# A gather-bound graph kernel: the target sums ahead of the one-hot products

## The chip, the cores and the metric

The kernel runs on one core of a Trainium2 chip. The metric is the device time of one execution in microseconds (us), lower is better. Three executions of the kernel before took 3038.53, 3026.66 and 3038.05 us: the median is 3038.05. The engines are called PE (TensorE, matrix products; PEld is its load of stationary operands), DVE (VectorE), ACT (ScalarE), POOL (GpSimd) and SP (SyncE, which only issues DMAs here); PEq, POOLq and so on are the engines' sequencers.

## The reference

A graph of 6250 nodes with 96 features each and 106250 edges (two directions of 50000 pairs, and the self loops), sorted by target. Two graph layers, each behind a layer norm and a relu, and each added to its input:

```python
# first model: a message for each edge, from both ends and the edge's features
message = _mlp(concatenate([x[row], x[col], edge_feat]), W_msg, ...)
x = x + segment_sum(message, col) + node_feat
# second model: twice a convolution with symmetric normalization
def gcn_conv(x, row, col, ew, W, b):
    h = x @ W
    deg = segment_sum(ew, col) + 1.0
    dinv = where(deg > 0, rsqrt(deg), 0.0)
    norm = dinv[row] * ew * dinv[col]
    agg = segment_sum(h[row] * norm[:, None], col)
    return agg + h * (dinv * dinv)[:, None] + b
h = relu(gcn_conv(h, ..., W1, b1))
h = relu(gcn_conv(h, ..., W2, b2))
x = x + h
```

What matters here is the line `segment_sum(h[row] * norm[:, None], col)`: for each edge the row of its source is fetched, weighted, and added to the row of its target. The kernel does it twice, once for each convolution. These two passes are what the change touches.

## The kernel before

The edges lie in tiles of 128, a tile to an SBUF column of 128 partitions; TQ = 4 tiles make a *group* of 512 edges, 16 groups a *turn*, and 13 turns (NIT) a *pass*. The class `GcnPass` writes one pass; `between_phase` runs the first of them (layer 0) behind the end of the first model, and `second_phase` the second (layer 1) after the rows of the first convolution are mixed and stored. A pass does two things for each group.

**Fetching the sources.** For 14 of a turn's 16 groups, POOL gathers the rows of the 512 sources from the table in HBM, with one indirect DMA for each tile (line 1280), four a group and 56 a turn, into the SBUF tile `gathered`, which holds one turn. The semaphore `ring[q]` counts the landed tiles of group q. Ahead of each chunk of four groups POOL waits until ACT has staged the sources' numbers (line 1327) and until PE has used what the chunk overwrites (`seg_done`). The two *hot* groups, 14 and 15, are not gathered: PE makes their rows by products with one-hot blocks. All 49 blocks of 128 nodes, split into three bf16 parts (`parts`), stay in SBUF; for each block and each of the four tiles PE multiplies a one-hot matrix [node, edge] with the parts (line 1374), so that over the 49 blocks four PSUM banks (2 to 5) fill up with the 512 rows. Seven blocks make a *batch* of 28 products, and batch i stands next to gathered group i: batches 0 to 6 make hot group 14, batches 7 to 13 hot group 15. DVE builds the one-hot matrices of a batch by seven compares of the sources' numbers with the node numbers (`build`, line 1415), alternately into two buffers, `work` for even batches and `hot_more` for odd ones; it may build batch i once batch i - 2 has been multiplied (`blocks_used`). When seven batches are through, DVE sums the three parts of each tile out of PSUM into `gathered` (`move`, line 1424, four reduces), and only then may the next batch open the banks anew (`rows_moved`).

**Adding to the targets.** The targets of a group lie in a window of W = 42 consecutive nodes. DVE makes the *one-hot rows* [edge, target], times the edge's weight (`spread`, lines 1431 and 1435). PE multiplies the four tiles of rows with them into PSUM bank 0 or 1 (`sums`, line 1389), and DVE adds the window to the running `aggT` (`add_sums`, line 1456). The address of a window is a register that DVE's sequencer loads first.

The order of a turn is written out by hand: `ORDER` is 0 to 7, 14, 8 to 13, 15, so hot group 14 is summed behind group 7 and hot group 15 last. PE walks through it with batch i ahead of the sums of group i. DVE works one group ahead: `turn` calls `prepare(s + 1)`, that is the build and the one-hot rows of the next group and, behind group 7 and at the end, `move`; then it calls `add_sums(s)`. `prepare` of the place with group 14 holds no build, since hot groups have no batch. PE's, ACT's and POOL's loops run over the 13 turns; DVE's runs over 12, and the last turn is written out behind it.

Of the kernel before, what the change touches and what calls it, by code (L numbers as in the profile page):

```python
# [81 lines left out]
def nth(n):  # L82

    return n + 1 + CREDIT
# [819 lines left out]
def window_base(eng, k, n):  # L904

    return eng.value_load(k.base_int[0:1, ds(n, 1)], min_val=0, max_val=N)


def turns_of_quads(eng, step):

    with eng.Fori(0, NIT - 1) as it:
        step(it, False)
    step(NIT - 1, True)
# [336 lines left out]
class GcnPass:  # L1250
# [110 lines left out]
    def tensor(self, pe):  # L1361
        k = self.k
        pe.sem_inc(self.seg_done, CREDIT)

        def blocks(it, i):

            h = i // PER_HOT
            pe.wait_ge(self.blocks_built, it * NGQ + i + 1)
            for b in range(BATCH):
                block = i % PER_HOT * BATCH + b  # L1370
                for j in range(TQ):
                    if block == 0:
                        pe.wait_ge(self.rows_moved, nth((it * HOT + h) * TQ + j - TQ))
                    ins = pe.matmul(k.bank[2 + j][:, 0:NS * D], k.hot_blocks[i % 2][:, b, j * P:(j + 1) * P],  # L1374
                                    k.parts[:, block, :, :].rearrange("p s d -> p (s d)"),
                                    start=(block == 0), stop=(block == NB - 1))
            ins.then_inc(self.blocks_used, 1)

        def sums(it, s):
            n = it * QR + s  # L1380
            q = self.order[s]
            if q in self.quads:
                pe.wait_ge(self.ring[q], it * (16 * TQ) + 16 * TQ)
            else:
                pe.wait_ge(self.rows_moved, nth((it * HOT + q - NGQ) * TQ + TQ - 1))
            pe.wait_ge(self.onehot_done, nth(n))
            pe.wait_ge(self.sum_done, nth(n - 2))
            for j in range(TQ):
                ins = pe.matmul(k.bank[s % 2][0:D, 0:W], k.gathered[:, q * TQ + j, :], k.pass_onehot[:, s % 2, j, :],  # L1389
                                start=(j == 0), stop=(j == TQ - 1))  # L1390
            ins.then_inc(self.seg_done, 1)

        if self.hot:
            self.own_rows(pe)
            pe.wait_ge(self.own_done, NG)
            pe.wait_ge(self.parts_ready, NG)
        with pe.Fori(0, NIT) as it:
            for s in range(QR):
                if self.hot and self.order[s] in self.quads:
                    blocks(it, self.order[s])  # L1400
                sums(it, s)

    def vector(self, dve):
        k = self.k
        for s in (self.sum_done, self.onehot_done, self.pick_done, self.blocks_used, self.rows_moved):
            dve.sem_inc(s, CREDIT)

        def build(it, i):
            h = i // PER_HOT
            dve.wait_ge(self.blocks_used, nth(it * NGQ + i - 2))  # L1410
            if i % PER_HOT == 0:
                dve.wait_ge(self.src_turned, it * HOT + h + 1)
            for b in range(BATCH):
                block = i % PER_HOT * BATCH + b
                ins = dve.tensor_scalar(k.hot_blocks[i % 2][:, b, :], k.src_rows[:, h, :], k.node_cols[:, block:block + 1],  # L1415
                                        None, ALU.is_equal)
            ins.then_inc(self.blocks_built, 1)

        def move(it, h):

            dve.wait_ge(self.blocks_used, nth(it * NGQ + (h + 1) * PER_HOT - 1))
            for j in range(TQ):
                parts = k.bank[2 + j][:, 0:NS * D].rearrange("p (s d) -> p d s", s=NS)
                dve.tensor_reduce(k.gathered[:, (NGQ + h) * TQ + j, :], parts, AX.X, ALU.add).then_inc(self.rows_moved, 1)

        def spread(it, s):
            n = it * QR + s
            row = it * QR + self.order[s]
            dve.wait_ge(self.seg_done, nth(n - 2))
            hot = k.pass_onehot[:, s % 2, :, :]  # L1430
            dve.tensor_tensor(hot, k.iota[:, :].unsqueeze(1).broadcast_to([P, TQ, W]),
                              k.rel_cols[:, ds(row, 1), :].rearrange("p a j -> p (a j)").unsqueeze(2)
                              .broadcast_to([P, TQ, W]), ALU.is_equal).then_inc(self.pick_done, 1)
            dve.wait_ge(self.pick_done, nth(n))
            dve.tensor_tensor(hot, hot, k.weight_cols[:, ds(row * TQ, TQ)].unsqueeze(2).broadcast_to([P, TQ, W]),  # L1435
                              ALU.mult)\
               .then_inc(self.onehot_done, 1)

        def prepare(it, s):
            it, s = it + s // QR, s % QR  # L1440
            q = self.order[s]
            if self.hot and q in self.quads:
                build(it, q)
            spread(it, s)
            if self.hot and q == PER_HOT:
                move(it, 0)
            if self.hot and s == QR - 1:
                move(it, 1)

        def add_sums(it, s):  # L1450
            n = it * QR + s
            base = window_base(dve, k, it * QR + self.order[s])
            dve.wait_ge(self.seg_done, nth(n))
            dve.wait_ge(self.sum_done, nth(n - 1))
            window = k.aggT[0:D, ds(base, W)]
            dve.tensor_tensor(window, window, k.bank[s % 2][0:D, 0:W], ALU.add).then_inc(self.sum_done, 1)  # L1456

        if self.hot:
            for g in range(NG + 1):
                if g < NG:  # L1460
                    dve.wait_ge(self.part0_done, g + 1)
                    rows = rows_in_bank(k, g)
                    dve.tensor_tensor(rows, rows, part_of_rows(k, g, 0), ALU.subtract).then_inc(self.rest_done, 1)
                if g > 0:
                    dve.wait_ge(self.part1_done, g)
                    dve.tensor_tensor(part_of_rows(k, g - 1, 2), rows_in_bank(k, g - 1), part_of_rows(k, g - 1, 1),
                                      ALU.subtract).then_inc(self.parts_ready, 1)
            dve.wait_ge(self.own_done, NG)

        def turn(it, last):  # L1470
            for s in range(QR):
                if not last or s + 1 < QR:
                    prepare(it, s + 1)
                add_sums(it, s)

        prepare(0, 0)
        turns_of_quads(dve, turn)

# [5 lines left out]
def rows_in_bank(k, g):  # L1484
    n = len(group(g))
    return part_bank(k, g)[:, 0:n * D].rearrange("p (t d) -> p t d", t=n)


def part_of_rows(k, g, s):
    t = group(g)  # L1490
    return k.parts[:, t[0]:t[-1] + 1, s, :]
# [369 lines left out]
```

## Time and profile before

One execution was profiled: its span from the first to the last instruction is 3029.7 us, its time 3031.4 us.

| engine | busy us | share of the span | instructions |
|---|---|---|---|
| PE | 2674.6 | 88% | 20859 |
| PEld | 2132.4 | 70% | 20859 |
| DVE | 2011.9 | 66% | 6629 |
| ACT | 667.7 | 22% | 1356 |
| POOL | 2172.5 | 72% | 2299 |

The two passes of the second model take the stretch from about 1130 us to 3000 us, with about 30 us between them. A busy engine is one with an instruction under way; POOL's time of issuing an instruction, some 0.3 us ahead of each gather, is not counted as busy, so that a POOL that goes from one gather to the next without a pause shows 75% and not 100%. The page's idle column tells how long an engine sat before the instructions of a line and what ended that; "issue" means that nothing the profile shows held it up. In a timeline each line is a run of like instructions of one engine.

### The profile page before, as it was taken

Reading aid. Unit: us, or ns where it says so; the run is one execution under the profiler, and the core shown is the slowest. Engines: PE = TensorE matmul, PEld = TensorE weight load, DVE = VectorE, ACT = ScalarE, POOL = GpSimd, SP = SyncE. Lnnn points to the kernel's source line nnn. Section 1 sums busy time; section 2 is a strip of 40 time slices with the busy share of each in tenths; the row PEclk is TensorE's granted clock in tenths of the full one; section 3 lists DMA queues with packets and bytes.
Section 4 is the critical chain, followed back from the end, with each engine's and each line's share of the span. In section 5 each row is a group of like instructions: output and inputs, shape, how many; then the busy total and the mean of one; then the engine's idle time right before and its main releaser. Section 6 shows DMA issues by size and latency. Waiting matters only on the chain. (4 is left out here: it accounts for less than half of the span.)

```text
span 3029.7 us, 67042 instructions
## 1 busy us (share of the span) xinstructions
PE 2674.6 (88%) x20859; PEld 2132.4 (70%) x20859; DVE 2011.9 (66%) x6629; ACT 667.7 (22%) x1356; POOL 2172.5 (72%) x2299
## 2 busy tenths in 40 slices
PE   5687699999999979888999899988998998889998
PEld 4422588888888867777777777777777777677776
DVE  5599367777777766666666666666666666666666
ACT  3397244444444442100000000003000000000000
POOL 4777777777777717777777777774777777777774
PEclk7555799999999969999999999997999999999998
DMA  6444444444444422222222222222222222222222
GB/s 162 126 126 123 114 114 113 106 114 114 106 114 114 106 56 48 46 47 47 46 47 46 49 49 47 47 43 70 51 46 47 46 46 47 50 47 47 47 46 55
DMA packets 167771, 220.67 MB, mean 73 GB/s; under 512 B 101034, under 2 KB 109454, under 8 KB 167406
## 3 DMA queue, kind: packets, MB, share of 16 engines
q0 software_dynamic: 73840, 120.91, 19.2%
q1 hardware_dynamic: 93582, 97.36, 10.9%
q14 instruction: 209, 1.71, 0.2%
q8 instruction: 28, 0.46, 0.1%
q10 hardware_dynamic: 112, 0.22, 0.0%
HBM read 192.10 MB, written 26.22 MB: 72 GB/s over the span
## 5 line engine op out<-in xcount | busy, mean ns | idle before, releaser
L1280 POOL DMA_INDIRECT gathered<-gather_tab,src_stage x1456 | 1388.5, 954 | 533.9 <-issue 531.8
L1374 PE MATMUL bank<-work 128*128 128x288 bf16 x5096 | 729.0, 306 | 89.7 <-DVE work L1415 89.7
L1374 PEld LDWEIGHTS bank<-work 128*128 128x128 bf16 x5096 | 527.1, 106 | 252.6 <-DVE work L1415 49.7
L1374 PE MATMUL bank<-work,hot_more 128*128 128x288 bf16 x5096 | 670.0, 288 | 33.2 <-DVE hot_more L1415 30.5
L950 POOL DMA_INDIRECT gathered<-gather_tab,src_stage x585 | 561.9, 960 | 179.1 <-issue 176.0
L1374 PEld LDWEIGHTS bank<-work,hot_more 128*128 128x128 bf16 x5096 | 498.2, 100 | 164.1 <-DVE hot_more L1415 32.6
L1415 DVE TENSOR_SCALAR hot_more<-src_rows,node_cols 128x512 bf16<-128x512 int16 x1274 | 397.4, 381 | 71.2 <-issue 58.3
L1327 ACT COPY src_stage<-src_cols 128x16 int32 (+1 forms) x104 | 21.2, 204 | 1730.7 <-DMA gathered<-gather_tab,src_stage 1730.7
L1415 DVE TENSOR_SCALAR work<-src_rows,node_cols 128x512 bf16<-128x512 int16 x1274 | 393.1, 378 | 0.7
L1389 PEld LDWEIGHTS bank<-work,gathered 128*96 128x96 f32 x3328 | 323.4, 164 | 87.0 <-issue 59.1
L1389 PE MATMUL bank<-work,gathered 128*96 128x42 f32 x3328 | 333.4, 252 | 54.6 <-DMA gathered<-gather_tab,src_stage 38.2
L1456 DVE TENSOR_TENSOR aggT<-aggT,bank 96x42 f32 x416 | 80.7, 194 | 447.6 <-PE bank L1389 387.9
L1026 PE MATMUL bank<-w3e,work 128*128 128x96 f32 x1664 | 290.3, 301 | 0.0
L1026 PEld LDWEIGHTS bank<-w3e,work 128*128 128x128 f32 x1664 | 261.5, 198 | 19.6 <-issue 1.9
L846 POOL DMA_INDIRECT gathered<-gather_tab,src_stage x208 | 202.0, 971 | 69.9 <-issue 59.4
L1025 PE MATMUL bank<-work 127*128 127x96 bf16 x832 | 175.6, 211 | 22.0 <-DMA work<-p_tab 15.9
L1036 PE MATMUL bank<-work 128*98 128x42 f32 x1664 | 177.3, 258 | 19.6 <-ACT work L1110 9.2
L1036 PEld LDWEIGHTS bank<-work 128*98 128x98 f32 x1664 | 167.2, 170 | 35.7 <-issue 22.6
L1110 ACT ACTIVATE work<-work 128x384 f32<-128x384 f32 x208 | 109.2, 525 | 297.9 <-DVE work L1175 297.0
L1435 DVE TENSOR_TENSOR work<-work,weight_cols 128x168 f32<-128x168 f32 x416 | 138.9, 334 | 48.2
L1085 ACT ACTIVATE work<-bank,wpack 96x512 f32<-96x512 f32 x208 | 140.3, 674 | 51.9 <-PE bank L1007 50.9
L1048 PE MATMUL bank<-nodes,hot_more 128*128 128x288 bf16 x1092 | 145.3, 290 | 3.8 <-DVE hot_more L1201 2.1
(187 smaller groups left out, 2653.2 us busy)
## 6 DMA issues: line engine op xcount, KB each, us to landing
gathered<-gather_tab,src_stage POOLq DMA_INDIRECT x2249, 2.5
work<-rel_tab SPq DMA_DIRECT2D x52, 512.0 KB
work<-edge_tab SPq DMA_DIRECT2D x104, 144.0 KB
far<-in_src_by_quad SPq DMA_DIRECT2D x56, 256.0 KB, 3.4
stash_tab<-gathered POOLq DMA_DIRECT2D x13, 768.0 KB, 3.6
gathered<-stash_tab SPq DMA_DIRECT2D x13, 768.0 KB
gather_tab<-rows SPq DMA_DIRECT2D x36, 192.0 KB
work<-p_tab SPq DMA_DIRECT2D x208, 23.6 KB
```

Of the source, the lines that this page charges most:

```text
L846: pool.indirect_dma_start(k.gathered[:, t, :], None, k.gather_tab, bass.IndirectOffsetOnAxis(ap=k.src_stage[:, t:t + 1], axis=0)).then_inc ...
L950: pool.indirect_dma_start(k.gathered[:, t, :], None, k.gather_tab, bass.IndirectOffsetOnAxis(ap=k.src_stage[:, t:t + 1], axis=0))\
L1025: pe.matmul(out, k.onehotT[0:KW, q % 2, e], k.p2w[0:KW, slot, :], start=True, stop=False)
L1026: ins = pe.matmul(out, k.edgeT[:, q % 2, e], k.w3e[:, :], start=False, stop=True)
L1036: ins = pe.matmul(k.bank[4][0:D + 2, 0:W], k.msg[:, q % 2, j, 0:D + 2], k.onehot[:, q % 2, j, :], start=(j == 0), stop=(j == TQ - 1))
L1048: ins = pe.matmul(k.bank[LATE_BANKS[j]][:, 0:NS * D], k.late_blocks[i % 2][:, b, j * P:(j + 1) * P], k.first_parts[:, block, :, :].rearran ...
L1085: act.activation(k.edgeT[0:D, q % 2, :], k.bank[0][0:D, :], ACT.Relu, bias=col(k, "L0_gnn_b_edge")).then_inc(self.edge_relu, 1)
L1280: pool.indirect_dma_start(k.gathered[:, t, :], None, k.gather_tab, bass.IndirectOffsetOnAxis(ap=k.src_stage[:, t:t + 1], axis=0))\
L1374: ins = pe.matmul(k.bank[2 + j][:, 0:NS * D], k.hot_blocks[i % 2][:, b, j * P:(j + 1) * P], k.parts[:, block, :, :].rearrange("p s d -> p ...
L1389: ins = pe.matmul(k.bank[s % 2][0:D, 0:W], k.gathered[:, q * TQ + j, :], k.pass_onehot[:, s % 2, j, :], start=(j == 0), stop=(j == TQ - 1))
L1415: ins = dve.tensor_scalar(k.hot_blocks[i % 2][:, b, :], k.src_rows[:, h, :], k.node_cols[:, block:block + 1], None, ALU.is_equal)
L1435: dve.tensor_tensor(hot, hot, k.weight_cols[:, ds(row * TQ, TQ)].unsqueeze(2).broadcast_to([P, TQ, W]), ALU.mult)\
```

## The change

On PE the target sums of a group stand ahead of the batch of the same number, and on DVE the one-hot rows stand ahead of the build. Nothing else changes.

```diff
         with pe.Fori(0, NIT) as it:
             for s in range(QR):
+                sums(it, s)
                 if self.hot and self.order[s] in self.quads:
                     blocks(it, self.order[s])
-                sums(it, s)
...
         def prepare(it, s):
             it, s = it + s // QR, s % QR
             q = self.order[s]
+            spread(it, s)
             if self.hot and q in self.quads:
                 build(it, q)
-            spread(it, s)
             if self.hot and q == PER_HOT:
                 move(it, 0)
             if self.hot and s == QR - 1:
                 move(it, 1)
```

PE's order in a turn was batch 0, sums 0, batch 1, sums 1 ... batch 7, sums 7, sums 14, batch 8, sums 8 ... batch 13, sums 13, sums 15. It becomes sums 0, batch 0 ... sums 7, batch 7, sums 14, sums 8, batch 8 ... sums 13, batch 13, sums 15. `prepare(0)` ahead of the first turn changes in the same way.

## Rows read from the trace of the kernel before

**Rows 1.** Groups by line, 1100 to 3030: busy, mean ns; idle before, releaser
```profile
L1280 POOL DMA_INDIRECT gathered<-gather_tab,src_stage x1456 | 1388.5, 954 | 533.9 <-issue 531.8 <-PE bank L1389 1.8 <-DMA gathered<-gather_tab,src_stage 0.3
...
L1435 DVE TENSOR_TENSOR work<-work,weight_cols 128x168 f32<-128x168 f32 x416 | 138.9, 334 | 48.2
L1431 DVE TENSOR_TENSOR work<-iota,rel_cols 128x168 f32<-128x168 f32 x416 | 137.7, 331 | 0.0
```

**Rows 2.** Waits, 1100 to 3030: us in total, times, longest
```profile
PE bank L1374 <- DVE work L1415: 89.7, 52, 5.0
...
PE bank L1389 <- DMA gathered<-gather_tab,src_stage: 38.2, 58, 0.9
```

**Rows 3.** Timeline of POOL, both passes' ends: start, length, instruction, idle before
```profile
1133.03 0.94 POOL L1280 DMA_INDIRECT gathered<-gather_tab,src_stage  x1 [58.90 <-issue]
...
1134.28 0.94 POOL L1280 DMA_INDIRECT gathered<-gather_tab,src_stage  x1 [0.30 <-issue]
...
2047.01 0.94 POOL L1280 DMA_INDIRECT gathered<-gather_tab,src_stage  x1 [0.30 <-issue]
2079.89 0.94 POOL L1280 DMA_INDIRECT gathered<-gather_tab,src_stage  x1 [31.94 <-issue]
...
2995.65 0.94 POOL L1280 DMA_INDIRECT gathered<-gather_tab,src_stage  x1 [0.30 <-issue]
```

**Rows 4.** Timeline, end of the first pass: batch 13, its reduces, sums 13 and 15
```profile
2045.48 3.60 PE L1374 MATMUL bank<-work,hot_more 128*128 128x288 bf16 x28
...
2049.12 1.55 DVE L1424 TENSOR_REDUCE gathered<-bank 128x96 f32<-128x288 f32 x4 [2.53 <-PE bank L1374]
...
2049.78 0.84 PE L1389 MATMUL bank<-work,gathered 128*96 128x42 f32 x8 [0.70 <-DMA gathered<-gather_tab,src_stage]
...
2050.91 0.84 PE L1389 MATMUL bank<-work,gathered 128*96 128x42 f32 x8 [0.28 <-DVE gathered L1424]
```

**Rows 5.** Timeline, end of the second pass: sums 15
```profile
2999.50 0.84 PE L1389 MATMUL bank<-work,gathered 128*96 128x42 f32 x8 [0.24 <-DVE gathered L1424]
```

**Rows 6.** Timeline of PE: the first batch of a pass, then one batch two turns running
```profile
1149.73 5.45 PE L1374 MATMUL bank<-work 128*128 128x288 bf16 x28 [4.90 <-DVE work L1415]
...
2412.13 5.28 PE L1374 MATMUL bank<-work 128*128 128x288 bf16 x28 [1.72 <-DVE work L1415]
...
2480.66 5.28 PE L1374 MATMUL bank<-work 128*128 128x288 bf16 x28 [1.73 <-DVE work L1415]
```

**Rows 7.** Timeline, the middle of a turn: batch 8 built and multiplied
```profile
1529.80 2.20 DVE L1415 TENSOR_SCALAR work<-src_rows,node_cols 128x512 bf16<-128x512 int16 x7
...
1532.06 5.28 PE L1374 MATMUL bank<-work 128*128 128x288 bf16 x28 [1.83 <-DVE work L1415]
```

**Rows 8.** Timeline, the end of a turn: reduces, builds 0 and 1, a gather, batch 1
```profile
2161.73 1.55 DVE L1424 TENSOR_REDUCE gathered<-bank 128x96 f32<-128x288 f32 x4 [2.38 <-PE bank L1374]
...
2163.30 1.92 DVE L1415 TENSOR_SCALAR work<-src_rows,node_cols 128x512 bf16<-128x512 int16 x7
...
2163.75 1.58 POOL L1280 DMA_INDIRECT gathered<-gather_tab,src_stage  x1 [0.30 <-issue]
...
2170.53 2.08 DVE L1415 TENSOR_SCALAR hot_more<-src_rows,node_cols 128x512 bf16<-128x512 int16 x7 [3.51 <-issue]
...
2172.68 3.60 PE L1374 MATMUL bank<-work,hot_more 128*128 128x288 bf16 x28 [3.08 <-DVE hot_more L1415]
```

**Rows 9.** Timeline, start of the second pass: a build behind one-hot rows, a gather
```profile
2098.49 2.06 DVE L1415 TENSOR_SCALAR hot_more<-src_rows,node_cols 128x512 bf16<-128x512 int16 x7
2098.61 1.03 POOL L1280 DMA_INDIRECT gathered<-gather_tab,src_stage  x1 [0.30 <-issue]
```

**Rows 10.** Timeline of PE waiting for gathers, then windows: busy, granted clock, DMA share, GB/s
```profile
1763.97 0.84 PE L1389 MATMUL bank<-work,gathered 128*96 128x42 f32 x8 [0.78 <-DMA gathered<-gather_tab,src_stage]
1764.64 3.60 PE L1374 MATMUL bank<-work,hot_more 128*128 128x288 bf16 x28
...
1760.00:1765.00 5.00, 4.22 (x38) 1.00 0.19 39
```

## The prediction

> **What bounds the kernel now.** I read the groups of instructions by line first, over the two passes of the second model alone (from 1100 us to the end). GpSimd's gathers are 1456 instructions, two passes of 728, which is 13 turns of 56; each is busy 954 ns on average with some 0.3 us before it, and of their 533.9 us of idle time only 1.8 us was ended by TensorE [rows 1]. The reader is to see there that GpSimd is never held: what lies between two gathers is its own issue, and one of 58.9 us ahead of the first pass [rows 3]. Second, GpSimd's timeline at both ends of each pass: the first pass runs from 1133.03 to 2047.01, the second from 2079.89 to 2995.65, so 913.98 and 915.76 us for 727 steps each, when two neighbours lie 1.25 us apart (1133.03 to 1134.28), which would make 908.8 [rows 3]. The queue of gathers runs flat through both passes, at 70.0 us a turn (56 x 1.25), and loses 12 us in all to stretched ones (5.2 + 7.0).
>
> Third, the waits. TensorE waits 89.7 us for the even batches' one-hot blocks, 52 times, that is twice a turn, and 38.2 us for gathers, 58 times [rows 2]. The first number is what the change can touch. Whether it is worth anything depends on the fourth view, the timeline of all engines at the end of a pass: the last gather is issued at 2047.01, group 13's sums start at 2049.78 when it has landed, and the last sums (group 15) at 2050.91, for 0.84 us, to 2051.75; batch 13 had been multiplied from 2045.48 on, while the gather was under way [rows 3, 4]. The second pass ends alike: last gather 2995.65, last sums 2999.50, 3.85 us later against 3.90 [rows 3, 5]. So GpSimd sets the time, and TensorE adds a tail of under 5 us after it.
>
> TensorE is close behind, though. It starts late in each pass (1149.73, against 1133.03 for the first gather), and while it has that to catch up, one of its turns takes 68.5 us (2412.13 to 2480.66, the same batch of two turns) against GpSimd's 70.0 [rows 3, 6].
>
> **The change, part by part.** Nothing is added or removed: as many products, sums, compares and one-hot rows are issued, no DMA is moved, and GpSimd's, ScalarE's and SyncE's programs keep their order. Only two pairs trade places on TensorE and on VectorE.
>
> *Middle of a turn, batch 8.* Now VectorE adds group 7's sums only after batch 7, and builds batch 8 behind that: the compares run from 1529.80, 2.20 us, and TensorE's products wait for them 1.83 us, until 1532.06; those products then take 5.28 us [rows 7] where a batch elsewhere takes 3.60 [rows 10]. Afterwards group 7's sums come ahead of batch 7, so batch 8's compares run beside batch 7's products, and the wait shrinks by 0 to 1.83 us; what is late then is VectorE itself, which still has batch 6's reduces, two groups' one-hot rows and two additions ahead of that build. I take half, 0.9 us a turn.
>
> *End of a turn.* Group 15's sums lose their cover: they wait for the reduces of batch 13, and group 13's sums used to lie between. Behind it VectorE's loop goes round, with 3.51 us of issue before batch 1's compares (to 2170.53), and TensorE waits 3.08 us for them (to 2172.68) [rows 8]. The change puts the one-hot rows of group 1, 331 + 334 ns [rows 1], between that gap and the compares: 0.7 us more on this chain. TensorE's turn becomes 68.5 - 0.9 + 0.7 = 68.3, with 67.4 to 69.2 as its ends.
>
> Both are hidden: a turn of 68.3 lies under GpSimd's 70.0, and the time TensorE saves becomes waiting for gathers. Such waits do not cost it its clock by the rows: group after group waits about 0.8 us (sums at 1763.97), the granted clock of 1760 to 1765 is 1.00, 2.4 GHz, and the next batch takes 3.60 us [rows 10].
>
> *End of a pass.* Here nothing hides the order. Batch 13 now waits in TensorE's queue behind group 13's sums, and these wait for the last gather. With T as the start of those sums: the products start at T + 0.67 (1763.97 to 1764.64 [rows 10]); the first reduce follows 3.64 us after a batch's start (2045.48 to 2049.12), the four reduces take 1.55, and the last sums start 0.24 behind them (2050.67 to 2050.91) [rows 4]. That is T + 6.10, against T + 1.13 now (2049.78 to 2050.91): 4.97 us a pass. The first pass's end holds back the second phase and its gathers, so both count: 9.9 us. With both batches at 5.28 us it would be 13.3.
>
> *Start of a pass.* Group 0's sums wait for its gathers ahead of batch 0. TensorE has the turns behind to catch this up in, and GpSimd does not wait for it: 0. If that cover were gone, the 3.6 us of one batch a pass.
>
> *GpSimd's own pace.* The new order puts the build right behind the one-hot rows, and makes it start on the end of a batch. When TensorE waits for gathers, that end is tied to them: a build would start 2.77 + 0.67 + 3.64 = 7.08 us after a gather's start, and a later one starts at 6 x 1.25 = 7.50, 0.42 into it. A gather 0.45 into a build that ran through in 1.92 us took 1.58 us instead of 0.94 [rows 8]; one 0.12 into a build that followed one-hot rows directly, as all will, took 1.03 [rows 9]. So the ends are -12 us (no stretched gather left, the loss above) and, once in each of 14 x 26 = 364 groups, 0.09 x 364 = +33 or 0.64 x 364 = +233 us. I go by [rows 9], the nearer case, and by the some 4 groups of a turn in which TensorE would wait for gathers: 26 x 4 x 0.09 = 9 us, about the 12 lost today. Net 0.
>
> The Trainium skill's GPSIMD Engine Reference, section 1 (Specifications), speaks against the change here: GpSimd shares its SBUF interfaces with VectorE, and contends with VectorE's instructions that read two SBUF inputs or run in a two-port mode. By that rule one-hot rows (two SBUF inputs) and compares form one longer stretch of contention, and the time would be that of the first rival; [rows 8, 9] agree that gathers stretch beside compares, by 0.64 and 0.09 us, but the mean of 954 ns against the ordinary 0.94 says that most gathers do not [rows 1, 3].
>
> **The sum.** +9.9 us. Against the profiled execution (span 3029.7, time 3031.4) this makes 3041.3; the median of the three runs lies 6.65 above that execution, at 3038.05, and from it I forecast 3048. The three runs themselves differ by 12 us.
>
> **Rivals.**
> *Gathers stretch.* If a gather in every group is caught at the phase worked out above, +33 us on top of the tail, 3081; half of that, 3064. It decides from 5 us on, where it takes the time over the half per cent. For it: the phase of 0.42 lies beside rows that stretch. Against: the phase slides while TensorE catches up, since its step a group is shorter than the gathers'. Ran-through builds in each group (+233, 3281) I take as very unlikely.
> *TensorE becomes the bound.* If nothing is won in the middle, and the end of a turn costs 0.7 and one more slow batch (5.28 - 3.60 = 1.68), its turn is 70.9. It decides from (2051.75 - 1149.73) / 13 = 69.4 on, the pace that just ends with the gathers now [rows 4, 6]; 13 x 1.5 x 2 = +39, 3077. Against: the middle's wait has a clear cause that the change removes.
> *The waits are worth something.* If the 12 us of stretched gathers go, because no build follows the four reduces as closely any more as the one of [rows 8] does (reduces from 2161.73, 1.55 us), the time is 3048 - 12 = 3036, not slower than before. Against: GpSimd isn't held by anything that the change touches.
> *The tail is hidden.* If the end of the pass waited for something else by 5 us, 3038. Nothing in [rows 4, 5] shows such a thing.
>
> **How the numbers follow.** The forecast has 0.55 (its own range, with the run's spread, 3038 to 3062); stretched gathers 0.14; TensorE as the bound 0.08; fewer stretched ones 0.13; hidden tail 0.10. What a measurement can tell from no change is about 0.5%, 15 us, so slower means over 3053. Slower: both slow rivals, 0.22, and the upper fifth of the forecast, 0.11. Faster, below 3023: only the far end of the fewer-stretched case, 0.04. The range goes from 3030 to 3075.
>
> **What would show it.** Right: GpSimd's passes again 914 to 916 us long; last sums of each pass 8 to 9 us after the last gather; no wait of about 1.8 us ahead of batch 8; TensorE waiting longer in total for gathers than 38.2 us; group 15's sums waiting for reduces every turn. Wrong: a mean gather well over 954 ns (first rival), or GpSimd waiting for TensorE's sums by tens of us (second).

## The result, and the profile after

The changed kernel takes 3041.05 us (median of 20 runs) beside 3033.34 us for the kernel before (20 runs on the same chips): a ratio of 1.0029, with a 95% interval of 1.0018 to 1.0040. Times 3033 that is 8.8 us more (5.5 to 12.1), where the prediction's sum was 9.9. By the half per cent that it set as the bound, this is no change. As a time the forecast was 3048 us, 7.0 too high; 4.7 of that is its base, the median of three runs (3038.05), where the twenty have 3033.34.

The profiled execution has a span of 3042.8 us against 3029.7, 13.1 more, of which not all is the change. The timeline of the kernel after, at both ends of both passes (start, length, engine, instruction, idle before):

```profile
1138.36 0.94 POOL L1280 DMA_INDIRECT gathered<-gather_tab,src_stage  x1 [62.37 <-issue]
...
2052.57 0.95 POOL L1280 DMA_INDIRECT gathered<-gather_tab,src_stage  x1 [0.30 <-issue]
2055.29 0.84 PE L1389 MATMUL bank<-work,gathered 128*96 128x42 f32 x8 [0.74 <-DMA gathered<-gather_tab,src_stage]
2055.96 3.60 PE L1374 MATMUL bank<-work,hot_more 128*128 128x288 bf16 x28
2059.60 1.55 DVE L1424 TENSOR_REDUCE gathered<-bank 128x96 f32<-128x288 f32 x4 [7.24 <-PE bank L1374]
2061.39 0.84 PE L1389 MATMUL bank<-work,gathered 128*96 128x42 f32 x8 [1.83 <-DVE aggT L1456]
...
2090.82 0.94 POOL L1280 DMA_INDIRECT gathered<-gather_tab,src_stage  x1 [37.30 <-issue]
...
3004.18 0.94 POOL L1280 DMA_INDIRECT gathered<-gather_tab,src_stage  x1 [0.30 <-issue]
...
3013.00 0.84 PE L1389 MATMUL bank<-work,gathered 128*96 128x42 f32 x8 [1.83 <-DVE aggT L1456]
```

Beside [rows 3 to 5] the 13.1 us come apart like this. The first gather of the first pass starts 5.33 us later (1138.36 - 1133.03), in a part that the change doesn't touch; executions of the one kernel before lie between 3020.6 and 3045.7. The first pass is 914.21 us long (before: 913.98), the second 913.36 (before: 915.76), so both together 2.2 us shorter. Between the passes, last gather to first gather, there are 38.25 us against 32.88, which is 5.37 more; from the last gather of the second pass to the end there are 38.62 against 34.05, 4.57 more. These two are the change: the last sums start 8.82 us after the last gather in both passes, against 3.90 and 3.85. One sees why in the five rows in the middle: sums 13 (2055.29) wait for the gather, batch 13 (2055.96) stands behind them in the queue, then come the reduces (2059.60), and only then sums 15 (2061.39). In [rows 4] the batch starts at 2045.48, ahead of the gather's landing.

Second view, the groups by line from 1100 us to the end (count, then busy and mean ns of one, then idle before and what ended it):

```profile
L1280 POOL DMA_INDIRECT gathered<-gather_tab,src_stage x1456 | 1386.4, 952 | 542.8 <-issue 539.1 <-PE bank L1389 2.4 <-DMA gathered<-gather_tab,src_stage 1.2
L1374 PE MATMUL bank<-work 128*128 128x288 bf16 x5096 | 709.0, 301 | 30.1 <-DVE work L1415 30.1
L1374 PE MATMUL bank<-work,hot_more 128*128 128x288 bf16 x5096 | 658.1, 286 | 0.8
```

GpSimd is held no more than in [rows 1], and its mean gather has gone from 954 to 952 ns. Third view, the waits of the same kernel (us in total, times, longest):

```profile
PE bank L1389 <- DMA gathered<-gather_tab,src_stage: 106.5, 160, 1.1
PE bank L1389 <- DVE aggT L1456: 52.9, 33, 1.9
PE bank L1374 <- DVE work L1415: 30.1, 27, 1.4
```

Beside [rows 2] TensorE waits 59.6 us less for the even batches (89.7 to 30.1) and 68.3 us more for gathers (38.2 to 106.5): what it won it waits off at the next landing.

### The profile page after: what moved, and what is told of

Same layout as the page of the kernel before. It is cut to its first block and busy times, and to the rows that moved or that the text cites. A ratio compares the mean times of both kernels' runs of the same rounds, so it can differ in the third digit from the quotient of the medians.

```text
span 3042.8 us, 67044 instructions
## 1 busy us (share of the span) xinstructions
PE 2676.0 (88%) x20859; PEld 2125.2 (70%) x20859; DVE 1987.9 (65%) x6629; ACT 668.4 (22%) x1356; POOL 2170.9 (71%) x2299
## 5 line engine op out<-in xcount | busy, mean ns | idle before, releaser
L1374 PE MATMUL bank<-work 128*128 128x288 bf16 x5096 | 709.0, 301 | 30.1 <-DVE work L1415 30.1
L1374 PE MATMUL bank<-work,hot_more 128*128 128x288 bf16 x5096 | 658.1, 286 | 0.8
L1389 PE MATMUL bank<-work,gathered 128*96 128x42 f32 x3328 | 344.7, 256 | 167.3 <-DMA gathered<-gather_tab,src_stage 106.5
L1424 DVE TENSOR_REDUCE gathered<-bank 128x96 f32<-128x288 f32 x208 | 80.7, 451 | 237.9 <-PE bank L1374 237.9
L1036 PE MATMUL bank<-work 128*98 128x42 f32 x1664 | 179.2, 259 | 20.1 <-ACT work L1110 10.4
L1431 DVE TENSOR_TENSOR work<-iota,rel_cols 128x168 f32<-128x168 f32 x416 | 133.8, 322 | 51.0 <-issue 51.0
```

The source lines that it names most:

```text
L1036: ins = pe.matmul(k.bank[4][0:D + 2, 0:W], k.msg[:, q % 2, j, 0:D + 2], k.onehot[:, q % 2, j, :], start=(j == 0), stop=(j == TQ - 1))
```

## The experiments

Eleven kernels; ratios are to the kernel before on the same chip, in brackets the 95% interval. A *pass* is counted from its first gather's start to its last, a *tail* from there to the start of the last sums. The theory was that GpSimd sets the length of the passes and that the tail is the whole price; the rivals were that it is paid in stretched gathers, or by a TensorE that had become the bound.

**1. TensorE's half alone.** The kernel before, with sums ahead of batches on TensorE only:

```diff
             for s in range(QR):
+                sums(it, s)
                 if self.hot and self.order[s] in self.quads:
                     blocks(it, self.order[s])
-                sums(it, s)
```

> The kernel before with TensorE's order alone changed (sums ahead of the batch); VectorE still builds a batch ahead of the one-hot rows. Tail theory (all of the time comes from batch 13 standing behind the last sums of a pass): last sums 8.8 us after the last gather in both passes, against 3.9, so +9 to +10 us, ratio 1.003, passes of gathers 913 to 916 us. Pace theory (the time comes from VectorE's new order, by stretched gathers): ratio 1.000. Batch 8's wait of 1.8 us in the middle of a turn should be gone here already, since VectorE may add group 7's sums ahead of batch 7; if the wait of some 3 us for batch 1 behind the turn's end is gone too, it was TensorE's order that removed it, if not, VectorE's.

Measured: 1.0100 (1.0082 to 1.0118), some 30 us (five runs, of which the profiled one was the slowest), tails 8.86 us, passes 921.84 and 933.0. The tail is as expected, but the passes are 25 us longer than before. Half of the change costs over three times what the whole does, which neither theory had. The timeline of this kernel at the end of a turn shows the place:

```profile
2606.22 1.55 DVE L1424 TENSOR_REDUCE gathered<-bank 128x96 f32<-128x288 f32 x4 [5.73 <-PE bank L1374]
2607.68 0.19 DVE L1456 TENSOR_TENSOR aggT<-aggT,bank 96x42 f32 x1
2607.79 1.92 DVE L1415 TENSOR_SCALAR work<-src_rows,node_cols 128x512 bf16<-128x512 int16 x7
2607.93 2.84 POOL L1280 DMA_INDIRECT gathered<-gather_tab,src_stage  x1 [0.30 <-issue]
...
2609.62 0.32 DVE L1431 TENSOR_TENSOR work<-iota,rel_cols 128x168 f32<-128x168 f32 x1
```

Build 0 follows the reduces and an addition with no wait between and runs through in 1.92 us; a gather issued 0.14 us into it takes 2.84 us instead of 0.94. It is the case of the first part of [rows 8], dearer. 18 builds of this kernel ran through in 1.92 us, against 10 before and none after; 20 gathers took 1.12 us or more, and lost 29.6 us.

**2. VectorE's half alone.** The kernel before, with the one-hot rows ahead of the build on VectorE only:

```diff
             q = self.order[s]
+            spread(it, s)
             if self.hot and q in self.quads:
                 build(it, q)
-            spread(it, s)
```

> The kernel before with VectorE's order alone changed (one-hot rows ahead of the build); TensorE multiplies a batch ahead of the sums, as before. Tail theory: last sums again 3.9 us after the last gather, ratio 1.000 with nothing over 0.2%. Pace theory: +9 us, ratio 1.003, and a mean gather over 954 ns. Batch 8's wait should grow from 1.83 to about 2.6 us, by the two one-hot rows of 0.33 us each and the step between them that now stand ahead of the compares.

Measured: 1.0008 (0.9993 to 1.0024), tails 3.86 and 3.82, passes 916.14 and 915.41. Its waits:

```profile
PE bank L1374 <- DVE work L1415: 131.4, 52, 5.6
...
PE bank L1389 <- DMA gathered<-gather_tab,src_stage: 5.8, 9, 0.8
```

TensorE waits longer for even batches (131.4 us against 89.7 in [rows 2]; 2.79 us ahead of batch 8, where 1.83 stood in [rows 7]), and hardly waits for gathers any more (5.8 against 38.2). It has nearly used up its reserve, and the time still doesn't move.

**3. The tail put back.** The kernel after, but in the second half of a turn (batches 8 to 13) the batch stands ahead of the sums again:

```diff
             for s in range(QR):
+                batch = self.hot and self.order[s] in self.quads
+                if batch and self.order[s] > PER_HOT:
+                    blocks(it, self.order[s])
                 sums(it, s)
-                if self.hot and self.order[s] in self.quads:
+                if batch and self.order[s] <= PER_HOT:
                     blocks(it, self.order[s])
```

> The changed kernel, with TensorE's batches 8 to 13 put back ahead of the sums of their group; batches 0 to 7 stay behind. Tail theory: the end of a pass is that of the kernel before, last sums 3.9 us after the last gather, ratio to before 1.000 (9 us less than the changed kernel), though TensorE no longer waits 1.8 us for batch 8 in the middle of each turn (26 x 1.8 = 47 us that then show as waits for gathers). If TensorE's waits set the time, ratio under 0.99. Pace theory: 1.003 as with the full change.

Measured: 1.0005 (0.9990 to 1.0020), passes 916.51 and 916.07. The end of its second pass:

```profile
3003.63 3.60 PE L1374 MATMUL bank<-work,hot_more 128*128 128x288 bf16 x28
...
3005.15 0.94 POOL L1280 DMA_INDIRECT gathered<-gather_tab,src_stage  x1 [0.30 <-issue]
...
3007.90 0.84 PE L1389 MATMUL bank<-work,gathered 128*96 128x42 f32 x8 [0.67 <-DMA gathered<-gather_tab,src_stage]
3009.06 0.84 PE L1389 MATMUL bank<-work,gathered 128*96 128x42 f32 x8 [0.31 <-DVE gathered L1427]
```

The batch runs beside the last gather again, the tail is 3.91 us, and the loss is gone to within what the interval tells. Between the passes, last gather to first gather, there are 33.45 us again (38.25 in the kernel after, 32.88 before), while the passes themselves are no shorter. That the order at the pass's end carries the price is shown.

**4. Fewer products.** The kernel after with 12 of the 28 products of each batch left out (the odd blocks of each batch aren't multiplied):

```diff
             for b in range(BATCH):
                 block = i % PER_HOT * BATCH + b
+                if b % 2:
+                    continue
                 for j in range(TQ):
```

> The changed kernel with 12 of each batch's 28 products left out (blocks 1, 3 and 5 of the seven), so the hot rows are not whole; VectorE builds all blocks as before. If GpSimd sets the time (tail theory), the passes of gathers stay at 913 to 916 us and only the tail shortens, by 12 x 0.12 = 1.5 us a pass: -3 us against the changed kernel, about +6 against before. If TensorE set it, 14 x 1.5 = 21 us of each turn of 70 would go: over 200 us less.

Measured: 1.0036 (1.0021 to 1.0050), passes 913.26 and 912.85, tails 8.97 and 8.64. In the windows of the passes (us, then busy time and instructions of PE, PEld, DVE, ACT and POOL, TensorE's granted clock, DMA share, GB/s) the kernel after shows

```profile
1160.00:2040.00 880.00, 787.19 (x6578) 630.28 (x6575) 558.50 (x1947) 36.88 (x123) 666.72 (x700) 0.97 0.22 47
```

and the one with fewer products

```profile
1160.00:2040.00 880.00, 648.93 (x4432) 481.13 (x4430) 568.44 (x1944) 37.08 (x124) 666.68 (x701) 0.82 0.23 47
```

TensorE is busy 138 us less, GpSimd makes 701 gathers where it made 700, and the passes are within 1 us: TensorE does not set their length, and that rival falls. The tail was to be shorter by the products left out, and was not, since the granted clock fell to 0.82 on average. At full clock, 2.4 GHz (1.00 granted between 2040 and 2045), a batch of 16 products takes 2.13 us here (2040.25); the last of the first pass takes 3.57 us, with 0.66 granted on average between 2050 and 2055. Behind the second pass 2.63 us of TensorE's sequencer's issue ahead of the output products, which the kernel after lacks, stand in the time too.

**5 and 6. What the change is worth to TensorE.** Both kernels with three of a group's four gathers, the fourth tile's rows left as they are, so that GpSimd has 42 gathers a turn and TensorE sets the pace:

```diff
                 for t in range(quads[0] * TQ, (quads[-1] + 1) * TQ):
+                    if t % TQ == TQ - 1:
+                        continue
...
-                pe.wait_ge(self.ring[q], it * (16 * TQ) + 16 * TQ)
+                pe.wait_ge(self.ring[q], it * (16 * (TQ - 1)) + 16 * (TQ - 1))
```

> The kernel before with three gathers a group instead of four (the fourth tile of each gathered group keeps old rows), so GpSimd needs 42 x 1.25 = 52.5 us a turn and TensorE or VectorE sets the pace. By the rows of before, TensorE's turn while it catches up is 68.5 us: 13 turns from the first batch make 890 us instead of 902, so some 12 us less a pass, 25 us less in all than the kernel before. This is the base for the next run.

> The changed kernel with three gathers a group instead of four (the fourth tile keeps old rows). It measures what the change does to TensorE's own turn, which the gathers hide otherwise. By the prediction's step (0.9 us won in the middle, 0.7 lost at the end) a turn is 68.3 us against 68.5: within 10 us of the run before it, 26 x 0.2 = 5 us less, and the tail (4.9 x 2) is not to be seen, since the last gather is long there. By the changed kernel's trace, where both waits behind the reduces are shorter, a turn is 65 to 66 us: 26 x 3 = 78 us less than the run before it.

Measured: 2980.31 us for the order of before, 2908.13 for the order of after (ratios 0.9823, 0.9790 to 0.9857, and 0.9585, 0.9551 to 0.9620). The groups by line of the order of before:

```profile
L1282 POOL DMA_INDIRECT gathered<-gather_tab,src_stage x1092 | 1078.0, 987 | 745.6 <-issue 448.6 <-PE bank L1391 296.1 <-DMA gathered<-gather_tab,src_stage 0.6
...
L1376 PE MATMUL bank<-work 128*128 128x288 bf16 x5096 | 706.2, 300 | 77.0 <-DVE work L1417 77.0
L1376 PE MATMUL bank<-work,hot_more 128*128 128x288 bf16 x5096 | 679.5, 290 | 45.4 <-DVE hot_more L1417 40.1
```

and of the order of after:

```profile
L1376 PE MATMUL bank<-work 128*128 128x288 bf16 x5096 | 709.0, 301 | 24.8 <-DVE work L1417 24.7
L1376 PE MATMUL bank<-work,hot_more 128*128 128x288 bf16 x5096 | 669.3, 286 | 5.3
```

GpSimd now waits 296.1 us for TensorE's sums (1.8 in [rows 1]), so TensorE's turn is what is timed. The new order takes 72.2 us out of 26 turns, 2.8 us each, tails paid; the waits for one-hot blocks fall from 117.1 us to 24.7 for the even batches and at most 5.3 for the odd ones. In the kernel as it stands this gain lies behind the gathers.

**7. One pass only.** The new order on both engines for the first pass, the old one for the second:

```diff
+                batch = self.hot and self.order[s] in self.quads
+                if batch and self.layer == 1:
+                    blocks(it, self.order[s])
                 sums(it, s)
-                if self.hot and self.order[s] in self.quads:
+                if batch and self.layer == 0:
                     blocks(it, self.order[s])
...
-            spread(it, s)
+            if self.layer == 0:
+                spread(it, s)
             if self.hot and q in self.quads:
                 build(it, q)
+            if self.layer != 0:
+                spread(it, s)
```

> The change in the first of the two passes alone; the second pass has the order of the kernel before on both engines. Tail theory: one tail of 8.8 and one of 3.9 us, +4.9 us, ratio 1.0016. If the first pass's longer tail were taken up by what lies between the passes, ratio 1.000; if the second pass cost nothing, 1.003.

Measured: 1.0020 (1.0005 to 1.0035), tails 8.79 and 3.90, passes 913.9 and 916.95. The price lies with the pass that has the order, once for each; the ratio alone could not tell one tail from two.

**8 and 9. Build 0 and the one-hot rows.** These ask why half of the change costs more than the whole. Number 8 is the kernel after, but at the end of a turn alone the build goes first again; number 9 is number 1 with the one-hot rows first there, which as a diff to the kernel after is the same lines with the conditions exchanged:

```diff
-            spread(it, s)
+            if q != 0:                # number 9: q == 0
+                spread(it, s)
             if self.hot and q in self.quads:
                 build(it, q)
+            if q == 0:                # number 9: q != 0
+                spread(it, s)
```

> The changed kernel, but at one place of a turn (group 0, behind the reduces of the turn before) the build stands ahead of the one-hot rows again. Run-through theory: a build right behind the reduces and an addition that waits for nothing runs through its seven compares in 1.92 us, and a gather issued in it takes 2.7 to 2.9 us; so 1.9 us a turn are lost in most turns, as with TensorE's half alone (20 long gathers, 30 us), ratio to before 1.010 to 1.018. Rival (each build of a turn has its part in the gathers' stretching, VectorE's order as a whole counts): ratio 1.003, as the full change, and no more than a few gathers over 1.12 us.

> TensorE's half of the change with VectorE's new order at that one place alone (group 0: one-hot rows ahead of the build; all other groups build first, as before). Run-through theory: the long gathers go, both passes of gathers fall back to 913 to 917 us from 922 and 933, only the two tails of 4.9 us stay: ratio 1.003. Rival (VectorE's order as a whole): ratio stays near 1.010.

Measured: number 8 1.0118 (1.0100 to 1.0136; four runs, of which the profiled one was the fastest), passes 914.36 and 934.58, 15 gathers of 1.12 us or more that lose 23.9 us, and 13 builds that ran through in 1.92 us. Its timeline:

```profile
2597.41 1.92 DVE L1415 TENSOR_SCALAR work<-src_rows,node_cols 128x512 bf16<-128x512 int16 x7
2597.56 2.82 POOL L1280 DMA_INDIRECT gathered<-gather_tab,src_stage  x1 [0.30 <-issue]
```

Number 9: 1.0023 (1.0011 to 1.0035), passes 913.56 and 911.23, 6 such gathers that lose 4.5 us. Its gathers by line, beside the 971 ns of number 1 and the 967 of number 8:

```profile
L1280 POOL DMA_INDIRECT gathered<-gather_tab,src_stage x1456 | 1383.6, 950 | 542.4 <-issue 538.7 <-PE bank L1389 2.1 <-DMA gathered<-gather_tab,src_stage 1.5
```

Two pairs that differ in this one place, 1.0029 to 1.0118 and 1.0100 to 1.0023: whether a build follows the reduces directly, once a turn, decides over some 27 and 23 us. (Number 9's passes are the shortest of all kernels with four gathers a group; number 11 tries whether they come without the long tail too.)

**10 and 11. Two attempts at a faster kernel.** Number 10 is the kernel before with the one-hot rows first at that one place; number 11 adds the order on TensorE of number 3, which keeps the short tail:

```diff
+            if q == 0:
+                spread(it, s)
             if self.hot and q in self.quads:
                 build(it, q)
-            spread(it, s)
+            if q != 0:
+                spread(it, s)
```

> The kernel before with VectorE's order changed at that one place alone; TensorE's order as before, so no longer tail. Run-through theory: of the 10 long gathers of the kernel before, 7 stand behind reduces with an addition that waits for nothing; they go, some 6 us less, ratio 0.998, which would beat both kernels. Rival (long gathers move elsewhere, or short stretches of 0.1 us take their place, as they did with VectorE's half alone): ratio 1.000.

> What the runs so far recommend, together: TensorE multiplies batches 0 to 7 behind the sums of their group (no wait for batch 8) and 8 to 13 ahead of them (short tail of 3.9 us), and VectorE builds first but for group 0, where the one-hot rows go first (fewest stretched gathers so far: 6 us lost in both passes, against 11 in the kernel before and 17 with the second half put back under VectorE's new order). Run-through theory: passes of 912 to 914 us, tails of 3.9, some 5 us less than the kernel before, ratio 0.998, which would beat both. Rival: the stretched gathers follow the phase between TensorE and the gathers and cannot be carried over from another order, ratio 1.000.

Measured: 0.9990 (0.9977 to 1.0003) and 0.9998 (0.9986 to 1.0011): neither can be told from before. Gathers of 0.97 us or more, each counted against the ordinary gather of its own execution, lose 13.9 us in number 10 (12 of 1.12 us or more, 7.7 us, and 83 shorter ones, 6.2 us) and 11.8 us in number 11 (5, 4.0 us, and 104, 7.8 us), where the kernel before loses 14.2 us and number 9 loses 9.4. So number 10, with 6 builds that still ran through, saves next to nothing. Number 11 saves 2.4 us, less than its interval can tell from none, and number 9's 4.8 us don't carry over whole to another order on TensorE. (The expectation of number 11 put the losses of number 9, of the kernel before and of number 3 at 6, 11 and 17 us; the traces have 9.4, 14.2 and 13.7.)

The ordinary gather itself also differs between these executions. Its median is 0.944 us in the traces of before, after and numbers 4 to 9, and 0.947 us in those of 1, 2, 3, 10 and 11, in the first model's gathers (line 950) as well, which no order here touches. Over the 1456 gathers of the passes this is some 3 us. With it number 11's passes, 915.0 and 915.8 us, come out no shorter than those of before, though its gathers lose less to stretches; and the passes of two executions cannot be compared closer than that. What sets it is not shown.

## Why the prediction came out, point by point

**GpSimd sets the time: held.** Passes of 914.21 and 913.36 us, where 914 to 916 was said; a TensorE that was made slower (2), faster (3, and the kernel after) or had less to do (4) leaves them between 912.85 and 916.51 us.

**The tail: held, in size too.** T + 6.10 against T + 1.13 was 4.97 us a pass; measured are 2061.39 - 2055.29 = 6.10, and 8.82 - 3.90 = 4.92 and 8.82 - 3.85 = 4.97. Group 15's sums wait 1.83 us for VectorE in the timeline; in the sum it was 1.55 + 0.24 = 1.79. Put back (3), the price goes; in one pass (7), one tail is long.

**The middle of a turn: right cause, size wrong.** Half of the 1.83 us was taken; the wait is gone altogether, and batch 8 runs at full clock besides (1.00 granted from 1608.5 to 1612.3 us, in the kernel before 0.74 from 1531.5 to 1538), 3.60 us where [rows 7] has 5.28. The timeline of the kernel after:

```profile
1605.54 2.06 DVE L1415 TENSOR_SCALAR work<-src_rows,node_cols 128x512 bf16<-128x512 int16 x7
...
1608.57 3.60 PE L1374 MATMUL bank<-work 128*128 128x288 bf16 x28
```

The build ends at 1607.60, nearly 1 us before its batch has its turn. VectorE being late itself, named as the next limit, did not come.

**The end of a turn: wrong, sign included.** The step put the one-hot rows of group 1 on the path, 0.7 us, and kept the 3.08 us wait of batch 1 and the 3.51 us of loop issue of [rows 8]. The timeline of the kernel after at the end of a turn:

```profile
1567.98 1.56 PE L1389 MATMUL bank<-work,gathered 128*96 128x42 f32 x16 [1.83 <-DVE aggT L1456]
1568.21 0.33 DVE L1435 TENSOR_TENSOR work<-work,weight_cols 128x168 f32<-128x168 f32 x1
1568.46 2.33 DVE L1415 TENSOR_SCALAR work<-src_rows,node_cols 128x512 bf16<-128x512 int16 x7
...
1570.93 5.32 PE L1374 MATMUL bank<-work 128*128 128x288 bf16 x28 [1.39 <-DVE work L1415]
...
1572.65 0.33 DVE L1431 TENSOR_TENSOR work<-iota,rel_cols 128x168 f32<-128x168 f32 x1 [1.76 <-issue]
1573.11 0.34 DVE L1435 TENSOR_TENSOR work<-work,weight_cols 128x168 f32<-128x168 f32 x1
1573.36 2.16 DVE L1415 TENSOR_SCALAR hot_more<-src_rows,node_cols 128x512 bf16<-128x512 int16 x7
...
1576.71 3.60 PE L1374 MATMUL bank<-work,hot_more 128*128 128x288 bf16 x28
```

The step looked at what comes into the stretch between build 0 and build 1, and not at what leaves it: the one-hot rows of group 0 go ahead of build 0, the gap of the loop is 1.76 us (why it is shorter is not shown), and from one build's start to the next there are 4.90 us (1568.46 to 1573.36) instead of 7.23 (2163.30 to 2170.53 in [rows 8]). Build 1 is done at 1575.52 and batch 1 starts at 1576.71 with no wait; in its place batch 0 waits 1.39 us and runs 5.32 us at a lower clock (0.68 granted from 1570.9 to 1576.3).

**TensorE's turn: wrong, without effect.** 68.3 us, with 67.4 as the lower end, is 0.2 below 68.5; with the gathers out of the way (5, 6) the order saves 2.8 us a turn, beyond the end of the range. Since GpSimd's 70.0 lies above either, 72 us of gain were hidden where the sum hid 5. Had TensorE set the time, this step would have put the forecast 67 us off. Its clock did not suffer from the added waits, as was said: 0.97 in the window above, 0.95 in the same one of the kernel before.

**GpSimd's own pace: the net of 0 held, between two terms that both moved.** Counted against the ordinary 0.944 us, gathers of 1.12 us or more went from 10 (8.9 us lost) to 4 (0.9 us), and stretches between 0.97 and 1.12 us from 65 (5.3 us) to 208 (10.4 us). Taken were 12 us won and 9 lost; it is 8.0 won and 5.1 lost, with 0.7 more lost on all the other gathers: 2.2 us net, as the passes have it. The step counted 104 added stretches at 0.09 us, and it is 143 at 0.04 us. That the two terms came near to cancelling is luck, since each was off in number or size. The phase that the step worked out, 0.42 us into a build, is there (0.49), and costs nothing:

```profile
2049.58 2.06 DVE L1415 TENSOR_SCALAR hot_more<-src_rows,node_cols 128x512 bf16<-128x512 int16 x7 [2.21 <-PE bank L1374]
2050.07 0.95 POOL L1280 DMA_INDIRECT gathered<-gather_tab,src_stage  x1 [0.30 <-DMA gathered<-gather_tab,src_stage]
```

What the text did not have is how much hangs on one place: it named the cause (a build that follows the reduces closely, in the rival of the fewer stretched gathers) for a gain of 12 us, and not that the new order on TensorE alone makes this case more frequent and costs 25 us, which only the one-hot rows in front of build 0 hold off (1, 8, 9).

**The rivals.** Stretched gathers: not in this kernel, but in numbers 1 and 8 (1.0100 and 1.0118), each of which differs by one place from a kernel without them (number 9 and the kernel after). TensorE as the bound: fell in 4. Fewer stretched gathers: its mechanism came (10 builds that ran through became none), and the short stretches took back most of the gain. Hidden tail: fell in 3.

## What to carry to other kernels

Where one engine's queue runs flat (without a pause), read the ends of its passes before the turns: an order that saves another engine 2.8 us a turn was worth nothing, and the same order cost 5 us wherever the flat queue stops, as it put work behind the last landing that used to run beside it. When instructions trade places, write down what leaves a stretch beside what enters it. And test the halves of a change alone: they need not add up, and here each order on one engine decided what the other's would cost.

## What the runs showed of the hardware

**A gather beside compares: held to the end of a run of seven.** A build ran through in 1.92 us 10 times in the kernel before, 18 times in number 1 and 13 times in number 8. Each time a gather had started between 0.45 us ahead of the build and 0.46 us into it, and it ended either some 0.12 us behind the last compare or 1.05 to 1.07, that is one ordinary gather later. So the length of such a gather goes by where it started and by which of the two ends it met: 1.58 us at 0.45 into the build with the early end [rows 8], 2.82 to 2.84 us at 0.14 to 0.15 with the late one in the lines of 1 and 8. The 40 builds of number 6 that have no gather beside them took 1.92 to 1.93 us too, so this is the length of an undisturbed build, and one of 2.06 us or more is a build that was lengthened itself. What stands ahead of a build matters, but does not decide alone. Of the 1794 builds behind one-hot rows in the kernel after and in 2, 3, 4 and 8, none ran through. Of the 24 in number 1 that follow the reduces and an addition, 15 did and 9 did not, and here is one of the 9, with its gather 0.13 us into it:

```profile
1358.97 2.06 DVE L1415 TENSOR_SCALAR work<-src_rows,node_cols 128x512 bf16<-128x512 int16 x7
1359.10 1.02 POOL L1280 DMA_INDIRECT gathered<-gather_tab,src_stage  x1 [0.30 <-issue]
```

Why one or the other comes is not shown. The Trainium skill's SBUF — State Buffer, in its section on the two separate sides of SBUF, tells of a port pair that VectorE and GpSimd share, which whoever starts first holds for the whole instruction, and of DMAs issued from GpSimd that stand still meanwhile. A hold that ends with one compare would be 1.92 / 7 = 0.27 us; the rows of 1 and 8 have 1.9 us, all seven, and the measurement decides: here the gather was held over the whole back-to-back run. That it is this port pair that holds it, no run here shows. The rule that the prediction drew from the Trainium skill's GPSIMD Engine Reference, section 1 (Specifications), by which one-hot rows and compares in a row would make one longer stretch of contention, is not what 8 and 9 show: one-hot rows in front of a build are what keeps the long gathers away there. For the short stretches the trace agrees in part: of the gathers that start beside one-hot rows, 128 of 195 take 0.97 to 1.12 us in the kernel after, and 24 of 277 in the kernel before.

**Less work on TensorE, lower clock.** With 12 of 28 products gone (4), the granted clock fell from 0.97 to 0.82 in the pass, while TensorE waited 375.8 us for gathers instead of 106.5, and at a pass's end a shorter batch took as long as the whole one, 3.57 us against 3.60.
